# Message passing on one core: weights products moved in front of a wait, gathers paced by outer products, sums gathered by groups

## The chip, the cores and the metric

The kernel runs on one core of a Trainium2 chip. A core has a matrix engine (TensorE, PE in the profile; PEld is its loading of weights), a vector engine (VectorE, DVE), an engine for activations and copies (ScalarE, ACT), a general engine that also writes the descriptors of indirect transfers (GpSimd, POOL), and a queue that only issues transfers (SyncE, SP). They run side by side and meet at semaphores. The metric is the device time of one whole execution in microseconds; lower is better.

## The reference, cut to what matters

```
edge_mats = (bond_features @ W_bond + b_bond).reshape(-1, 32, 32)   # 400000 edges, 16 features each
h = atom_features                                                   # 12500 nodes x 32
for _ in range(4):
    msg = jnp.einsum('eij,ej->ei', edge_mats, h[nbr])
    agg = jax.ops.segment_sum(msg, dst, num_segments=n_atoms)
    h = _gru_cell(agg, h, W_ih, W_hh, b_ih, b_hh)
```

A layer norm and a relu stand ahead of it, the result is added to x, and a second, cheaper graph layer follows (weighted sums over the same edges). The change is in the loop of four steps.

## The kernel before

Edges are first sorted by the node that they are summed into and written to a table in HBM, in records of 21 floats: 16 bond features and a one (`K1 = 17` factors), the number of the other node, its weight and places. That is done by lines 530 to 870. Then comes the loop of four steps that the change is in, and after it the second layer (lines 1400 to 1700).

A step handles 3232 tiles of 128 edges. An iteration takes `J3 = 16` tiles, a group is `GI = 2` iterations, so that a step has 202 iterations in `NGR = 101` groups. Groups take turns with two sets of buffers (`b` is 0 or 1). The hardware loop at `Fori(1, NGR // 2)` holds two groups; the first two groups and the last of a step stand outside it, with `past` at 0, 1 and 2 for "no group lies behind", "one does", "two do".

What happens to one iteration:

- SyncE loads its records (`rec`, counted by `rec3_loaded`).
- GpSimd issues 16 indirect gathers, one for each tile, which fetch the 32 values of h of 128 edges each (`h_rows<-h_table,rec`, L1121). Each of them adds 16 to the semaphore `s_hg` of its buffer (`h_gathered`) when it has landed. There are four buffers.
- VectorE spreads the rows over four quarters (`spread_h`, L1167, tile `h_by_quarter`) when all 16 have landed, and multiplies the 17 factors with a mask of chunks (`make_a`, L1159, `a_masked`). Both have two buffers, and both wait until the outer products of the iteration two before are done.
- TensorE makes 16 outer products (L1307, `outer`), two of them in a turn of a ring of two PSUM buffers: `NB = 8` turns. Each turn adds 1 to `s_t` (`outer_in_psum`), which starts at 16.
- ScalarE copies each turn to SBUF (L1353, `outer_sums`), which frees the PSUM buffer.

For each group, TensorE then multiplies the copied sums of the group before with the 17 blocks of weights (`weigh`, L1275, result `msg_psum`: "weights products"). VectorE runs a scan over the result (L1176), TensorE transposes it (`turn_scan`, L1292), ScalarE copies and stores it in `chunk_sums`. A small count of degrees rides along (L1188, L1190, L1284, L1196).

When all groups of a step are done, GpSimd gathers the sum of each node's last chunk: 98 indirect gathers of 128 nodes (L1131, `outer_sums<-chunk_sums,last_chunk`). They are used in `NG = 14` groups of `GB = 7`, each with a semaphore of its own (`s_g[g]`, `sums_gathered`). For each such group VectorE adds what crosses quarters (`aggregate`, L1232 to L1236), TensorE transposes (L1321) and multiplies with the gate weights (L1327), ScalarE copies (L1364) and applies sigmoid and tanh (L1368, L1370), VectorE makes the new h (`update`, L1247 to L1252), and SyncE stores it. The next step's gathers wait for all stores.

Every engine runs its own instructions in the order in which they are written. Two places set the order around the change. On TensorE, each of the 16 turns of a group is followed by one weights product of the group before (the last by two). On GpSimd, three kinds of wait stand among the gathers: at the first of an iteration (`u == 0`) for the outer products of the iteration two before, and for the landing of all gathers of the iteration before; at the ninth (`u == HALF`) for the landing of the eight just issued.

Of the kernel before, what the change touches and what calls it, by code (L numbers as in the profile page):

```python
# [40 lines left out]
J3 = 16  # L41
GI = 2
TU = 4
RB = 4
GB = 7
# [6 lines left out]
K1 = 17  # L52
# [40 lines left out]
def gnn_program(nc, x, src, dst, attr, weight, w_bond, b_bond, w_ih, w_hh, b_ih, b_hh, out):  # L93
# [26 lines left out]
    USES = ((NGR + 1) // 2, NGR // 2)  # L120
# [18 lines left out]
    with outer:  # L139
# [42 lines left out]
        def hold(engine):  # L182

            engine.sem_inc(s_seen, 1)  # L184
# [692 lines left out]
        with lay:  # L877
# [116 lines left out]
            s_hg = [sem(f"h_gathered{j}") for j in range(RB)]  # L994
# [30 lines left out]
            NB = J3 // GPB  # L1025
            RING = 2
            HALF = J3 // 2
            KC = K1 * CPT
            with ExitStack() as c7:
                sb, pb = alloc(c7)  # L1030
# [67 lines left out]
                @block.gpsimd  # L1098
                def _(pool):
                    def step(s):  # L1100
                        pool.wait_ge(s_hw, s * (16 * NG))
                        hold(pool)

                        def group(n0, ng, b, i, g, past):
                            for j in range(GI):
                                r = b * GI + j
                                pool.wait_ge(s_rec[r], (s * USES[b] + i) * 16 + 16)
                                pool.wait_ge(s_hb, n0 + j + 1)
                                hold(pool)
                                for u in range(J3):  # L1110
                                    if u == 0 and past:
                                        pool.wait_ge(s_t, n0 * NB + (j * NB + NB))
                                        hold(pool)
                                    if u == 0 and (j or past):
                                        other = b * GI if j else (1 - b) * GI + GI - 1
                                        pool.wait_ge(s_hg[other], (s * USES[b if j else 1 - b] + i) * (16 * J3) + (16 * J3 if j or b else 0))
                                        hold(pool)
                                    if u == HALF:
                                        pool.wait_ge(s_hg[r], (s * USES[b] + i) * (16 * J3) + 16 * u)
                                        hold(pool)  # L1120
                                    pool.indirect_dma_start(  # L1121
                                        out=hb[r][:, u, :], out_offset=None, in_=ht,
                                        in_offset=bass.IndirectOffsetOnAxis(ap=rec[r][:, u, W_DST:W_DST + 1].bitcast(I32), axis=0)
                                    ).then_inc(s_hg[r], 16)
                        groups_of_step(pool, s, group)
                        for b in range(2):
                            pool.wait_ge(s_st[b], s * (16 * TU * USES[b]) + 16 * TU * USES[b])
                        hold(pool)
                        for g in range(NG):
                            for h in range(g * GB, (g + 1) * GB):  # L1130
                                pool.indirect_dma_start(  # L1131
                                    out=sums[:, h, :], out_offset=None, in_=st,
                                    in_offset=bass.IndirectOffsetOnAxis(ap=last_chunk[:, h:h + 1], axis=0)).then_inc(s_g[g], 16)
                    nsteps(pool, step)
# [128 lines left out]
                def _(pe):  # L1263
# [5 lines left out]
                    def step(s):  # L1269
# [24 lines left out]

                        def group(n0, ng, b, i, g_, past):
                            for j in range(GI):
                                pe.wait_ge(s_a, n0 + (j + RB + 1))
                                pe.wait_ge(s_hb, n0 + (j + RB + 1))
                                for g in range(NB):
                                    if g == NB // 2 and j == 1 and past == 2:  # L1300
                                        pe.wait_ge(s_dd, s * CS + g_)
                                        turn_scan(ng - 2, b)
                                    if g == NB - 2 and j == 0 and past == 2:
                                        count_dst(ng - 2, g_)
                                    pe.wait_ge(s_ts, n0 * NB + (j * NB + g + 1))
                                    for u in range(GPB):
                                        last = pe.matmul(pt[g % RING][:, u, 0:KC], hq[j][:, g * GPB + u, :, :].rearrange("p q d -> p (q d)"),  # L1307
                                                         am[j][:, g * GPB + u, :, :].rearrange("p k c -> p (k c)"), start=True, stop=True)
                                    last.then_inc(s_t, 1)
                                    if past:  # L1310
                                        k = j * NB + g
                                        weigh(ng - 1, 1 - b, n0 * NB + RING, k, k + 1 if k < GI * NB - 1 else K1)
                        groups_of_step(pe, s, group)
                        turn_scan(s * NGR + NGR - 2, 1)
                        weigh(s * NGR + NGR - 1, 0, s * (IT3 * NB) + IT3 * NB + RING, 0, K1)
# [398 lines left out]
```

## Time and profile before

| | |
|---|---|
| time before, median of 3 runs | 32319.07 us (32286.0 to 32350.53) |
| the profiled execution's own time | 32274.89 us |
| its span, first to last instruction | 32273.3 us |
| mean granted TensorE clock | 0.740 of full speed |
| busy: PE 56%, DVE 38%, ACT 20%, POOL 60% of the span | |
| gathers of h (L1121) | 12928, in four steps |

The four steps lie between about 6170 us and 27060 us. No engine is busy all the time on the average over the span. Which of them sets the pace is to be read inside a step, from what each waits for.

### The profile page before, as it was taken

To read this page: it belongs to the slowest core of one execution; us is meant where nothing else is said; L and a number is where in the kernel's file an instruction comes from. 1 tells how busy PE (TensorE), PEld (TensorE's weight loads), DVE (VectorE), ACT (ScalarE), POOL (GpSimd) and SP (SyncE) were. 2 spreads that over 40 slices of the span, in tenths; PEclk is the share of its full clock that TensorE was granted. 3 is DMA by queue.
4 is the path that set the end of the run, shared out by engine and by line. 5 is a ranking of instruction groups with operands and counts; after the bars stand their busy time and mean duration, and the time that the engine had idled before them with its cause. 6 is when DMAs were issued, how large, how long until landed. Compare 5 with 4: busy or idle time off the path is not lost. (4 is left out here: it accounts for less than half of the span.)

```text
span 32273.3 us, 273443 instructions
## 1 busy us (share of the span) xinstructions
PE 18163.8 (56%) x73252; PEld 11524.0 (36%) x73253; DVE 12351.7 (38%) x18995; ACT 6409.3 (20%) x11838; POOL 19241.6 (60%) x19883
## 2 busy tenths in 40 slices
PE   5555555477777667777757777766777772000004
PEld 4333333244444344444434444434444441000003
DVE  7666666433333333333333333333333332111113
ACT  4222222222222122222212222212222221000000
POOL 2555555566666556666656666655666665777772
PEclk5666666688888778888878888878888885555555
DMA  2222222211111111111111111111111111222224
GB/s 92 86 91 86 86 87 87 52 28 29 28 29 28 25 26 29 28 29 28 29 23 28 29 28 29 28 25 28 28 28 29 28 29 35 55 55 55 55 55 124
DMA packets 2423091, 1449.77 MB, mean 45 GB/s; under 512 B 1772221, under 2 KB 2253002, under 8 KB 2404167
## 3 DMA queue, kind: packets, MB, share of 16 engines
q1 hardware_dynamic: 720484, 980.18, 10.3%
q0 software_dynamic: 635936, 335.84, 6.8%
q10 hardware_dynamic: 1066560, 132.51, 2.7%
q8 instruction: 40, 0.66, 0.0%
q14 instruction: 71, 0.58, 0.0%
HBM read 1035.83 MB, written 411.12 MB: 45 GB/s over the span
## 5 line engine op out<-in xcount | busy, mean ns | idle before, releaser
L1121 POOL DMA_INDIRECT h_rows<-h_table,rec x12928 | 12228.0, 946 | 7885.5 <-issue 4696.2
L1307 PE MATMUL outer<-a_masked,h_by_quarter 128*128 128x272 f32 x25856 | 8241.9, 448 | 5999.7 <-DVE h_by_quarter L1167 5999.7
L1307 PEld LDWEIGHTS outer<-a_masked,h_by_quarter 128*128 128x128 f32 x25856 | 5505.4, 219 | 10098.4 <-issue 8975.2
L1275 PE MATMUL msg_psum<-outer_sums,w_bond_blocks 128*128 128x512 f32 x13736 | 7635.7, 645 | 0.0
L1353 ACT COPY outer_sums<-outer 128x544 f32<-128x544 f32 x6464 | 3957.8, 612 | 15777.1 <-PE outer L1307 12265.0
L868 POOL DMA_INDIRECT edges_by_node<-row,place x3125 | 3001.3, 960 | 2555.3 <-DVE row L792 1144.4
L1607 POOL DMA_INDIRECT messages_by_bucket<-ms,ix x3232 | 3423.2, 1059 | 1145.4 <-issue 1120.8
L1159 DVE TENSOR_TENSOR a_masked<-rec,gates 128x4352 f32<-128x4352 f32 x808 | 3781.7, 4680 | 21.8 <-DMA rec<-edges_by_node 21.8
L1167 DVE TENSOR_TENSOR h_by_quarter<-h_rows,gates 128x2048 f32<-128x2048 f32 x808 | 1848.8, 2288 | 4477.3 <-DMA h_rows<-h_table,rec 4368.5
L1275 PEld LDWEIGHTS msg_psum<-outer_sums,w_bond_blocks 128*128 128x128 f32 x13736 | 2893.1, 211 | 882.6 <-issue 222.0
L1176 DVE TENSOR_TENSOR_SCAN scan<-carry_flags,scan,msg_psum 128x512 f32<-128x512 f32 x404 | 517.1, 1280 | 5633.8 <-issue 3475.5
L654 PE MATMUL nextf<-o_hi,o_lo 128*128 128x98 bf16 x3125 | 535.9, 246 | 2263.9 <-ACT next_free L709 1317.6
L661 PE MATMUL plook<-next_free,ot_f 128*128 128x98 f32 x6250 | 1452.3, 371 | 0.6
L1582 PE MATMUL pgt<-ident_f,gl 128*128 128x128 f32 x404 | 109.5, 426 | 2219.7 <-DMA gl<-g_by_chunk 1961.1
L654 PEld LDWEIGHTS nextf<-o_hi,o_lo 128*128 128x128 bf16 x3125 | 337.7, 122 | 2701.6 <-issue 2659.3
L1588 PE MATMUL pgb<-ident_f,gsp_by_chunk_of_tile 128*128 128x128 f32 x404 | 109.8, 427 | 2033.6 <-DVE gsp_by_chunk_of_tile L1512 1273.6
L661 PEld LDWEIGHTS plook<-next_free,ot_f 128*128 128x128 f32 x6250 | 1220.7, 267 | 30.9 <-issue 2.1
L1196 DVE TENSOR_TENSOR node_d<-node_d,scan_t_psum 128x98 f32<-128x98 f32 x396 | 102.6, 259 | 2847.1 <-PE scan_t_psum L1284 1507.5
L1521 DVE COPY weights_psum<-rec 128x16 f32<-128x16 f32 x202 | 39.0, 193 | 2918.6 <-DMA messages_by_bucket<-ms,ix 2424.2
L709 ACT COPY next_free<-nextf 128x98 f32<-128x98 f32 x1875 | 445.0, 237 | 3492.0 <-remote 2516.0
L827 DVE SCALAR_TENSOR_TENSOR junk<-key_row,key_f,constants_psum 128x128 bf16<-128x128 f32 (+1 forms) x3125 | 1050.1, 396 | 2.2 <-DMA key_row<-source_keys 2.2
L644 PE MATMUL nextb<-o_bd,ones_b 128*128 128x490 bf16 x2496 | 966.2, 531 | 0.0
(273 smaller groups left out, 12568.7 us busy)
## 6 DMA issues: line engine op xcount, KB each, us to landing
h_rows<-h_table,rec POOLq DMA_INDIRECT x12928
key_row<-source_keys SPq DMA_DIRECT2D x125, 1600.0 KB
rec<-edges_by_node SPq DMA_DIRECT2D x1010, 168.0 KB
carry_flags<-carry_flags SPq DMA_DIRECT2D x505, 256.0 KB
chunk_sums<-scan_t ACTq DMA_DIRECT2D x1616, 64.0 KB
low_key_row<-source_low_keys SPq DMA_DIRECT2D x126, 800.0 KB
mr<-messages_by_bucket SPq DMA_DIRECT2D x220, 392.0 KB, 3.1
messages_by_bucket<-zeros SPq DMA_DIRECT2D x125, 689.5 KB
```

Of the source, the lines that this page charges most:

```text
L644: pe.matmul(nextb[:, 0:SW], ones_b[:], dst_tiles(was + r, S), start=False, stop=False, skip_group_check=True)
L654: last = pe.matmul(nextf[:, 0:HB], o_lo[b][:, s * S + j, :], o_hi[b][:, s * S + j, :], start=False, stop=False, skip_group_check=True)
L661: last = pe.matmul(plook[(b + s) % 2][:, j * HB:(j + 1) * HB], ot_f[b][:, s * S + j, :], nfs[k][:], start=True, stop=True, skip_group_chec ...
L827: last = dve.scalar_tensor_tensor(out=junk[j][:, 0:m, :], in0=by_tile[:, u - m + 1:u + 1, :], scalar=key_f[b][:, u:u + 1], in1=pcon[:, 3 - ...
L868: pool.indirect_dma_start(out=r3, out_offset=bass.IndirectOffsetOnAxis(ap=place[b][:, u:u + 1], axis=0), in_=row[b][:, u, :], in_offset=No ...
L1121: pool.indirect_dma_start(out=hb[r][:, u, :], out_offset=None, in_=ht, in_offset=bass.IndirectOffsetOnAxis(ap=rec[r][:, u, W_DST:W_DST + 1 ...
L1159: dve.tensor_tensor(am[j][:], rec[r][:, :, 0:K1].unsqueeze(3).broadcast_to([P, J3, K1, CPT]), mask_ps.unsqueeze(1).unsqueeze(1).broadcast_ ...
L1167: dve.tensor_tensor(hq[j][:], hb[r][:].unsqueeze(2).broadcast_to([P, J3, NQ, D]), quarter_ps.unsqueeze(1).unsqueeze(3).broadcast_to([P, J3 ...
L1275: last = pe.matmul(pm[:, 0:GW], wb[:, k, :], ts[b][:, k, :], start=(k == 0), stop=(k == K1 - 1))
L1307: last = pe.matmul(pt[g % RING][:, u, 0:KC], hq[j][:, g * GPB + u, :, :].rearrange("p q d -> p (q d)"), am[j][:, g * GPB + u, :, :].rearra ...
L1353: act.copy(ts[b][:, :, at:at + w].rearrange("p k (u c) -> p u k c", c=CPT), pt[g % RING][:, :, 0:KC].rearrange("p u (k c) -> p u k c", k=K ...
L1607: pool.indirect_dma_start(out=m2_all, out_offset=bass.IndirectOffsetOnAxis(ap=ix[r][:, u:u + 1], axis=0), in_=ms[r][:, u, :], in_offset=No ...
```

## The change

Three edits, all in the loop of four steps.

- TensorE (`group`): the weights products of the group before no longer follow the turns of outer products one by one. Eight of them stand ahead of the first iteration's wait for `a_made` and `h_spread`, nine ahead of the second's. The outer products of an iteration then follow each other, with the small count or the transposes between two of them as before.
- GpSimd (gathers of h): both waits for landings are gone. At the first gather of an iteration only the wait for the outer products of the iteration two before is left (and those for the records and for the free buffer). At the eleventh (`u == LATER`, 10) there is a new wait, for four of the eight turns of the iteration just before.
- GpSimd (sums): before each group of seven gathers but the first, it waits until the seven before have landed.

```diff
+            LATER = HALF + 2
...
-                                    if u == 0 and past:
-                                        pool.wait_ge(s_t, n0 * NB + (j * NB + NB))
-                                        hold(pool)
-                                    if u == 0 and (j or past):
-                                        other = b * GI if j else (1 - b) * GI + GI - 1
-                                        pool.wait_ge(s_hg[other], (s * USES[b if j else 1 - b] + i) * (16 * J3) + (16 * J3 if j or b else 0))
-                                        hold(pool)
-                                    if u == HALF:
-                                        pool.wait_ge(s_hg[r], (s * USES[b] + i) * (16 * J3) + 16 * u)
+                                    if u in (0, LATER) and past:
+                                        pool.wait_ge(s_t, n0 * NB + (j * NB + NB + (HALF // GPB if u else 0)))
                                         hold(pool)
...
                         for g in range(NG):
+                            if g:
+                                pool.wait_ge(s_g[g - 1], s * (16 * GB) + 16 * GB)
+                                hold(pool)
...
                             for j in range(GI):
+                                if past:
+                                    weigh(ng - 1, 1 - b, n0 * NB + RING, K1 * j // GI, K1 * (j + 1) // GI)
                                 pe.wait_ge(s_a, n0 + (j + RB + 1))
...
                                     last.then_inc(s_t, 1)
-                                    if past:
-                                        k = j * NB + g
-                                        weigh(ng - 1, 1 - b, n0 * NB + RING, k, k + 1 if k < GI * NB - 1 else K1)
```

How the instructions stand on TensorE, at the head of the hardware loop. Before (`outer` are the outer products, `msg_psum` the weights products; the waits of an instruction stand behind it):

```order
L1305 ISA [waits h_spread,a_made]
L1307 MATMUL outer<-a_masked,h_by_quarter 128x272 [waits outer_copied]
L1307 MATMUL outer<-a_masked,h_by_quarter 128x272
L1272 REGISTER_ALU
L1273 ISA [waits outer_copied]
L1275 MATMUL msg_psum<-outer_sums,w_bond_blocks 128x512 [waits scanned]
L1307 MATMUL outer<-a_masked,h_by_quarter 128x272 [waits outer_copied]
L1307 MATMUL outer<-a_masked,h_by_quarter 128x272
L1275 MATMUL msg_psum<-outer_sums,w_bond_blocks 128x512
L1305 REGISTER_ALU
```

And now, at the same place:

```order
L1270 ISA [waits outer_copied]
L1272 MATMUL msg_psum<-outer_sums,w_bond_blocks 128x512 [waits scanned]
L1272 MATMUL msg_psum<-outer_sums,w_bond_blocks 128x512 x7
L1296 REGISTER_ALU
L1304 REGISTER_ALU [waits h_spread,a_made]
L1306 MATMUL outer<-a_masked,h_by_quarter 128x272 [waits outer_copied]
L1306 MATMUL outer<-a_masked,h_by_quarter 128x272
L1306 MATMUL outer<-a_masked,h_by_quarter 128x272 [waits outer_copied]
L1306 MATMUL outer<-a_masked,h_by_quarter 128x272
```

Eight weights products have moved from between the outer products to ahead of the wait for `h_spread`.

On GpSimd, one iteration of the hardware loop (buffer 3). Before:

```order
L1108 REGISTER_ALU [waits rec3_loaded3]
L1112 REGISTER_ALU [waits h_spread]
L1116 REGISTER_ALU [waits outer_in_psum]
L1121 DMA h_rows<-h_table,rec_3 128x32 [waits h_gathered2]
L1121 DMA h_rows<-h_table,rec_3 128x32 x7
L1121 DMA h_rows<-h_table,rec_3 128x32 [waits h_gathered3]
L1121 DMA h_rows<-h_table,rec_3 128x32 x7
```

And now:

```order
L1109 REGISTER_ALU [waits rec3_loaded3]
L1113 REGISTER_ALU [waits h_spread]
L1115 DMA h_rows<-h_table,rec_3 128x32 [waits outer_in_psum]
L1115 DMA h_rows<-h_table,rec_3 128x32 x9
L1113 REGISTER_ALU
L1115 DMA h_rows<-h_table,rec_3 128x32 [waits outer_in_psum]
L1115 DMA h_rows<-h_table,rec_3 128x32 x5
```

Both waits for `h_gathered` are gone, and the second wait has moved from the ninth gather to the eleventh and looks at the outer products.

## Rows read from the trace of the kernel before

**Rows 1.** The page's costliest groups: busy and mean, then idle before and releaser.

```profile
L1121 POOL DMA_INDIRECT h_rows<-h_table,rec x12928 | 12228.0, 946 | 7885.5 <-issue 4696.2
...
L1353 ACT COPY outer_sums<-outer 128x544 f32<-128x544 f32 x6464 | 3957.8, 612 | 15777.1 <-PE outer L1307 12265.0
...
L868 POOL DMA_INDIRECT edges_by_node<-row,place x3125 | 3001.3, 960 | 2555.3 <-DVE row L792 1144.4
L1607 POOL DMA_INDIRECT messages_by_bucket<-ms,ix x3232 | 3423.2, 1059 | 1145.4 <-issue 1120.8
L1159 DVE TENSOR_TENSOR a_masked<-rec,gates 128x4352 f32<-128x4352 f32 x808 | 3781.7, 4680 | 21.8 <-DMA rec<-edges_by_node 21.8
```

**Rows 2.** Timeline of GpSimd: start, duration; idle in brackets. The second step's ends.

```profile
11392.40 0.94 POOL L1121 DMA_INDIRECT h_rows<-h_table,rec  x1 [92.46 <-issue]
...
16345.27 0.96 POOL L1121 DMA_INDIRECT h_rows<-h_table,rec  x1 [0.31 <-issue]
```

**Rows 3.** Timeline of GpSimd inside the second step.

```profile
15001.81 0.94 POOL L1121 DMA_INDIRECT h_rows<-h_table,rec  x1 [1.48 <-issue]
...
15021.12 0.94 POOL L1121 DMA_INDIRECT h_rows<-h_table,rec  x1 [0.30 <-issue]
15024.30 0.94 POOL L1121 DMA_INDIRECT h_rows<-h_table,rec  x1 [2.24 <-DMA h_rows<-h_table,rec]
...
15033.06 0.95 POOL L1121 DMA_INDIRECT h_rows<-h_table,rec  x1 [0.31 <-issue]
15036.22 0.95 POOL L1121 DMA_INDIRECT h_rows<-h_table,rec  x1 [2.21 <-DMA h_rows<-h_table,rec]
...
15048.32 0.94 POOL L1121 DMA_INDIRECT h_rows<-h_table,rec  x1 [2.40 <-DMA h_rows<-h_table,rec]
...
15097.67 0.94 POOL L1121 DMA_INDIRECT h_rows<-h_table,rec  x1 [4.08 <-DMA h_rows<-h_table,rec]
```

**Rows 4.** Timeline of the other engines in the same iteration.

```profile
15023.54 2.29 DVE L1167 TENSOR_TENSOR h_by_quarter<-h_rows,gates 128x2048 f32<-128x2048 f32 x1 [8.38 <-DMA h_rows<-h_table,rec]
...
15025.75 4.68 DVE L1159 TENSOR_TENSOR a_masked<-rec,gates 128x4352 f32<-128x4352 f32 x1
...
15026.07 2.18 PE L1307 MATMUL outer<-a_masked,h_by_quarter 128*128 128x272 f32 x4 [7.59 <-DVE h_by_quarter L1167]
...
15041.86 1.88 PE L1275 MATMUL msg_psum<-outer_sums,w_bond_blocks 128*128 128x512 f32 x4
```

**Rows 5.** Timeline where outer products, or weights products, follow each other alone.

```profile
11154.12 14.76 PE L1275 MATMUL msg_psum<-outer_sums,w_bond_blocks 128*128 128x512 f32 x34
...
11441.82 9.74 PE L1307 MATMUL outer<-a_masked,h_by_quarter 128*128 128x272 f32 x32 [14.13 <-DVE h_by_quarter L1167]
...
11447.82 0.61 ACT L1353 COPY outer_sums<-outer 128x544 f32<-128x544 f32 x1 [0.30 <-issue]
```

**Rows 6.** Granted clock of one stretch (PEclk is the third number from the end).

```profile
11400.00:16100.00 4700.00, 3332.43 (x10448) 2060.81 (x10448) 1662.04 (x947) 980.98 (x1621) 2900.28 (x3067) 0.85 0.16 28
```

**Rows 7.** The gathers of sums, first step: durations, first and last start.

```profile
L1131 POOL DMA_INDIRECT outer_sums<-chunk_sums,last_chunk x98: 942/947/1141, 11176.1 to 11299.0; - x98
```

**Rows 8.** Timeline of that stretch.

```profile
11192.58 3.36 PE L1327 MATMUL gates<-w_gru,h_by_quarter 66*128 66x128 f32 x14 [1.05 <-ACT h_by_quarter L1365]
...
11209.87 0.54 ACT L1368 ACTIVATE h_by_quarter<-gates 128x448 f32<-128x448 f32 x1 [16.03 <-remote]
...
11299.00 0.95 POOL L1131 DMA_INDIRECT outer_sums<-chunk_sums,last_chunk  x1 [0.30 <-issue]
11314.18 0.55 ACT L1368 ACTIVATE h_by_quarter<-gates 128x448 f32<-128x448 f32 x1 [24.95 <-remote]
...
11372.97 0.39 DVE L1232 TENSOR_TENSOR agg_h_one<-outer_sums,has_edges 128x224 f32<-128x224 f32 x1
```

**Rows 9.** Who waited for whom: us in total, times, longest. Sorting, then one step.

```profile
ACT next_free L709 <- remote: 2465.8, 486, 16.7
...
ACT outer_sums L1353 <- PE outer L1307: 2883.8, 1067, 32.5
```

## The prediction

> **What bounds the kernel now.** I read first the page's costliest groups, then the timeline of GpSimd inside a step, then that of the other engines beside it. The groups alone mislead: GpSimd is busy for 12228 us with the gathers of h and idle for 7885 us before them [rows 1]. The timeline shows what that idle time is. A gather starts 1.25 us after the one before (8.76 us from 15024.30 to 15033.06 for seven), but after every eighth there is a hole of 2.2 to 2.4 us instead of 0.30 [rows 3]: the eight must have landed before the ninth is issued. In the same iteration TensorE sat idle for 7.59 us until VectorE had spread h, and VectorE for 8.38 us until the gathers had landed [rows 4]. So nobody makes GpSimd wait but its own landings, and everybody waits for GpSimd: its stream sets the pace of all 808 iterations. The second step's 3232 gathers start between 11392.40 and 16345.27 us, 4952.87 us for 3231 intervals, or 24.53 us for the 16 of an iteration [rows 2]. In the sums at a step's end it is otherwise. The 98 gathers take only 122.9 us [rows 7], yet the next step's first gather comes at 11392.40, 216.3 us after the first of them. There ScalarE's sigmoid starts at 11209.87, though TensorE's gate products started at 11192.58 and take 3.36 us: 13.9 us late, and the profile names no releaser on the core ("remote") [rows 8].
>
> **The change part by part.** *Waits for landings gone.* An iteration of gathers alone is 16 x 1.251 = 20.02 us. Once in 80 gathers there is a hole of 1.48 us that no wait explains [rows 3]; it stays, and costs 1.18 / 5 = 0.24 us an iteration. That gives 20.26 us against 24.53: the two landing waits and their longer cases (4.08 us in one row [rows 3]) were worth 4.27 us. A gather that is issued without a look at the one before costs the same, as the 98 sums show (median 947 ns, 1.267 us apart) [rows 7].
>
> *What is late next.* The new waits look at outer products. Count from the start of an iteration's stream: its last gather starts at 18.8, VectorE starts to spread 2.42 us later (15021.12 to 15023.54), TensorE starts its outer products 2.53 us after that (15023.54 to 15026.07) [rows 3, 4], at 23.7. Where outer products stood alone, ScalarE began to copy the fourth turn 6.0 us after their start (11441.82 to 11447.82) [rows 5], so the fourth turn is done by 29.7. GpSimd comes to the eleventh gather of the next iteration at 20.3 + 12.5 = 32.8. It finds the wait fulfilled, with 3.1 us to spare. The wait at the first gather looks at an iteration further back and has more. Behind either wait only gathers are queued, so a wait that holds costs its length once.
>
> *Weights products moved.* They cost 14.76 / 17 = 0.868 us each, an iteration's 8.5 of them 7.4 us. Eight turns of outer products alone take 9.74 us, their slow start included [rows 5]. With about 0.6 us for the count or the transposes the sum is 17.7 us. Interleaved, the same work went from 15026.07 to 15043.74, also 17.7 us [rows 4]. The work is the same; what moves is where it lies. Now 7.4 us of it fill the wait for h, and the outer products, for which GpSimd waits, end 8 us after the spread instead of 17. Without this edit three weights products would stand among the first four turns, 3 x 0.868 = 2.6 us on the 6.0, and use up most of the 3.1 us, so the edit is cover for the second. TensorE's 17.7 us fit into 20.3 with 2.6 to spare; ScalarE's eight copies of 0.61 us and VectorE's mask of 4.68 us [rows 1] fit by far. The first weights product of a group waits for the last copy (0.7 us) and for a scan that VectorE can now do earlier. I take 0.14 us an iteration for late landings that reach TensorE, so 20.4 us. Saved: 4.13 x 202 = 834 us a step, 3336 us in all.
>
> *End of a step.* The last nine weights products now stand ahead of the last spread, so the tail behind it is shorter by some 7.5 us: 30 us in four steps.
>
> *Sums by groups.* The new wait costs a hole of 1.9 us above the usual 0.30 for each of 13 groups, 25 us. A group comes each 7 x 1.25 + 1.92 = 10.7 us; the last has landed at 13 x 10.7 + 7.5 + 2.4 = 149 us. From the last aggregate (11372.97) to the next step's first gather (11392.40) took 19.4 us [rows 2, 8]. So 168 us against 216.3: 48 us less, 192 in all, if the late sigmoids go with the unbroken stream. If they stay, it is 25 us more for each step, 100 in all. The pattern speaks for the first: no such delay was named in a step's loop, where every eight gathers are followed by a hole [rows 9], and after the last gather (11299.00) one more sigmoid was late, at 11314.18, and none after it [rows 8].
>
> *The sum.* 32274.89 - 3336 - 192 - 30 = 28717 us against the profiled execution's own time. The median of the runs shown is 44 us above that execution; I add it and say **28760 us**.
>
> *A rule that speaks against it.* VectorE's mask runs for 4.68 us of each iteration beside the gathers, and the gathers started beside it keep their 0.94 to 0.95 us [rows 3, 4]. The Trainium skill ("DMA: Bandwidth & Descriptors", section "SWDGE vs HWDGE vs iDMA") says that GpSimd writes its descriptors to rings in SBUF, and that VectorE locks it out of there in some of its modes. By that rule a denser stream would meet VectorE more often and could be held for up to the mask's 4.68 us, which would eat the whole gain; by the row it is not held at all, and I take the row.
>
> **The rivals.** (a) *The stream gets slower or TensorE takes over.* The scatters of the second layer, issued beside other transfers, take 1059 ns each where those of the sorting take 960 [rows 1]. At 1.36 us a gather an iteration would be 22.0 us, 1.6 more: 30,050 us. TensorE is the other candidate: it had 0.85 of the full clock in this stretch [rows 6], and its start of an iteration ran at half (2.18 us for the first turn [rows 4], against 9.74 / 8 on the average). With 4 us more of that its chain is 21.7 us: 29,800 us. For it: only 2.6 us of slack. Against: its idle time gets shorter, not longer. Up to 23.5 us, so 29,500 to 31,300.
>
> (b) *TensorE's signals come late under an unbroken stream.* Slower than before. In the sums a stream of 16 us was enough for a signal to be 13.9 us late, and in the sorting ScalarE waited 2466 us in 486 such cases with no releaser named [rows 8, 9]. In the steps' loop, ScalarE's 1067 waits were for TensorE's own matmuls [rows 9], but there no stream ran longer than 10 us. The change takes these holes away. If one such delay hits the first four turns of an iteration, it takes the slack of 3.1 us and adds 10.8 us to it: 31.2 us, 808 x 10.8 = 8730 more, 37,500 us. It decides from 4.13 us an iteration on, less than one delay in two iterations; when it holds, GpSimd's own new waits break the stream, which would limit it. Against: more than a thousand waits in one step's loop without one of that kind, where the sorting has hundreds. So something else than the stream alone must be needed.
>
> (c) *Nothing gained.* The new waits hold GpSimd for as long as the old. That takes 7.4 us on a path with 3.1 to spare: 32,300 us. Nothing in the rows asks for it.
>
> **How the numbers follow.** The forecast with 20.3 to 20.9 us an iteration has 0.62, its own range 28,500 to 29,150. (a) has 0.16, (b) 0.18, (c) 0.04. The range of 8 in 10 goes from 28,450 (no late landings, all of the sums' gain) to 32,350, which takes in the forecast, (a) and (c) and leaves out (b). What a measurement can tell from no change here is 0.2%, 65 us. Faster: 0.62 + 0.16 = 0.78. Within: 0.03, of (c). Slower: 0.18 and the rest of (c), 0.19.
>
> **What would show it.** In the profile after: gathers 1.25 us apart with no hole after the eighth or at an iteration's start, GpSimd's group idle near 0.31 us per gather; 20.3 to 20.9 us an iteration; the wait of TensorE for the spread down from 7.6 to 2 to 3 us; eight weights products ahead of each such wait; holes of 2.2 us after each seventh gather of sums, sigmoids within 0.1 us of the gate products, 168 us from the first sum to the next step. Wrong would be: "remote" in ScalarE's waits inside the loop (b), GpSimd idle at the eleventh gather (b or c), gathers longer than 0.95 us, or TensorE without a wait for the spread (a).

## The result, and the profile after

The changed kernel takes 32935.92 us (median; 32901.64 to 32953.74), the kernel before 32322.59 us on the same chip: a ratio of 1.0192, 95% interval 1.0181 to 1.0203. It is 1.9% slower. Forecast were 28,760 us and a range to 32,350.

The page's costliest groups of the kernel after (busy, mean | idle before, releaser), against [rows 1]:

```profile
L1115 POOL DMA_INDIRECT h_rows<-h_table,rec x12928 | 12229.0, 946 | 8548.2 <-PE outer L1306 4324.0
...
L1349 ACT COPY outer_sums<-outer 128x544 f32<-128x544 f32 x6464 | 3904.3, 613 | 16676.5 <-remote 8882.8
```

The timeline of the kernel after: the sums of the first step, the second step's first gather, two iterations in it, its last gather (start, duration; idle and releaser in brackets). It answers to [rows 2 to 5] and [rows 8].

```profile
11422.51 3.35 PE L1323 MATMUL gates<-w_gru,h_by_quarter 66*128 66x128 f32 x14 [1.05 <-issue]
...
11425.90 0.54 ACT L1364 ACTIVATE h_by_quarter<-gates 128x448 f32<-128x448 f32 x1 [2.14 <-issue]
...
11436.78 0.54 ACT L1364 ACTIVATE h_by_quarter<-gates 128x448 f32<-128x448 f32 x1 [3.44 <-PE gates L1323]
...
11576.11 0.95 POOL L1115 DMA_INDIRECT h_rows<-h_table,rec  x1 [21.36 <-issue]
...
15027.41 2.00 PE L1306 MATMUL outer<-a_masked,h_by_quarter 128*128 128x272 f32 x8
...
15032.72 0.95 POOL L1115 DMA_INDIRECT h_rows<-h_table,rec  x1 [0.30 <-issue]
15035.81 1.35 ACT L1349 COPY outer_sums<-outer 128x544 f32<-128x544 f32 x2 [15.00 <-remote]
...
15036.47 6.42 PE L1306 MATMUL outer<-a_masked,h_by_quarter 128*128 128x272 f32 x16 [7.06 <-ACT outer_sums L1349]
...
15041.25 0.95 POOL L1115 DMA_INDIRECT h_rows<-h_table,rec  x1 [7.59 <-PE outer L1306]
...
15053.83 0.61 ACT L1349 COPY outer_sums<-outer 128x544 f32<-128x544 f32 x1 [8.03 <-issue]
...
15060.01 0.95 POOL L1115 DMA_INDIRECT h_rows<-h_table,rec  x1 [0.30 <-issue]
15061.30 0.61 ACT L1349 COPY outer_sums<-outer 128x544 f32<-128x544 f32 x1 [6.86 <-remote]
...
15064.96 0.95 POOL L1115 DMA_INDIRECT h_rows<-h_table,rec  x1 [4.00 <-PE outer L1306]
...
16741.80 0.96 POOL L1115 DMA_INDIRECT h_rows<-h_table,rec  x1 [0.30 <-issue]
```

The reader is to see three things. The holes after every eighth gather are gone: from 15041.25 to 15060.01 sixteen gathers start 1.25 us apart. In their place stands one hole an iteration, at the eleventh gather (7.59 us, 4.00 us), where GpSimd waits for outer products. And TensorE had issued two turns of outer products at 15027.41, 2.00 us of work, but ScalarE copies the first of them at 15035.81, and the profile names nobody on the core as its releaser. TensorE has no third PSUM buffer and stands still for 7.06 us. This is the rule in the second step and no single case: in at least 98% of its iterations one of the first four turns or more is copied over 1.5 us after its last matmul, in the kernel before in none.

Waits of the kernel after in the second step (us in total, times, longest), against [rows 9], where ScalarE's waits had TensorE's own matmuls as their releaser:

```profile
DVE h_by_quarter L1164 <- DMA h_rows<-h_table,rec: 2163.5, 194, 20.2
ACT outer_sums L1349 <- remote: 2160.7, 281, 17.7
ACT outer_sums L1349 <- PE outer L1306: 1353.8, 814, 10.4
POOL h_rows L1115 <- PE outer L1306: 1086.1, 187, 10.3
```

Where the time came from, by the starts of gathers. A step's gathers take 5171.9, 5165.7, 5172.3 and 5187.5 us (before: 4958.8, 4952.9, 4955.3, 4953.2), 877 us more in four steps; 25.6 us an iteration instead of 24.5. From a step's last gather to the next step's first are 207 us instead of 264; with what follows the last step's last gather (56 us less) that is 226 us less. The stages ahead of the loop, which the change leaves alone, take 27 us more. Together 678 us, as much as the two profiled executions differ by (spans 32951.7 and 32273.3 us). TensorE's granted clock in the step is 0.85 in both kernels (third number from the end, against [rows 6]), so the clock has no part in it:

```profile
11600.00:16700.00 5100.00, 3593.58 (x10918) 2155.34 (x10918) 1731.41 (x988) 1010.12 (x1690) 3015.82 (x3189) 0.85 0.15 27
```

### The profile page after: what moved, and what is told of

Read it like the earlier page. It is cut to its first block and busy times, and to the rows that moved or that the text cites. A ratio compares the mean times of both kernels' runs of the same rounds, so it can differ in the third digit from the quotient of the medians.

```text
span 32951.7 us, 272479 instructions
## 1 busy us (share of the span) xinstructions
PE 18574.1 (56%) x73252; PEld 11514.7 (35%) x73253; DVE 12323.4 (37%) x18995; ACT 6360.1 (19%) x11838; POOL 19252.0 (58%) x19883
## 5 line engine op out<-in xcount | busy, mean ns | idle before, releaser
L1306 PE MATMUL outer<-a_masked,h_by_quarter 128*128 128x272 f32 x25856 | 8417.2, 481 | 6074.2 <-ACT outer_sums L1349 3068.6
L1306 PEld LDWEIGHTS outer<-a_masked,h_by_quarter 128*128 128x128 f32 x25856 | 5728.4, 234 | 8618.9 <-issue 3845.7
L1272 PE MATMUL msg_psum<-outer_sums,w_bond_blocks 128*128 128x512 f32 x13736 | 6078.7, 596 | 321.7 <-issue 240.2
L1272 PEld LDWEIGHTS msg_psum<-outer_sums,w_bond_blocks 128*128 128x128 f32 x13736 | 2581.7, 190 | 3434.4 <-issue 3402.8
L839 DVE TENSOR_TENSOR slots_times_bucket<-plook,o_hi 128x490 f32<-128x490 f32 x625 | 413.6, 662 | 1470.6 <-remote 1441.9
```

The costliest lines, as they stand in the source:

```text
L1272: last = pe.matmul(pm[:, 0:GW], wb[:, k, :], ts[b][:, k, :], start=(k == 0), stop=(k == K1 - 1))
```

## The experiments

Every kernel was timed beside the kernel before on the same chip; ratios are to it. "Late" is ScalarE's wait for outer products with no releaser named, in 4000 us inside the second step (1703.4 us in 222 cases in the changed kernel, none before).

The chips differ in a stage that no experiment but e13, e15 and e16 touches. On the chip of e5, e6, e7 and e9 the kernel before takes 31,679 us, on the others 32,205 to 32,323 us; in the sorting an iteration of 25 scatters takes 39.4 to 40.2 us there and 44 to 45 us elsewhere where its code is the same. So kernels of different chips are compared here by their ratios and by the us of an iteration in the steps, and not by their times.

### Which of the three edits costs

**e1**, GpSimd's old waits back into the changed kernel:

```diff
-                                    if u in (0, LATER) and past:
-                                        pool.wait_ge(s_t, n0 * NB + (j * NB + NB + (HALF // GPB if u else 0)))
+                                    if u == 0 and past:
+                                        pool.wait_ge(s_t, n0 * NB + (j * NB + NB))
...
+                                    if u == 0 and (j or past):
...
+                                        pool.wait_ge(s_hg[other], (s * USES[b if j else 1 - b] + i) * (16 * J3) + (16 * J3 if j or b else 0))
...
+                                    if u == HALF:
+                                        pool.wait_ge(s_hg[r], (s * USES[b] + i) * (16 * J3) + 16 * u)
```

> The changed kernel with the old waits of GpSimd (all landed at the first gather, eight landed at the ninth, the outer products two iterations back); TensorE's new order and the sums by groups stay. Theory S (an unbroken stream of gathers makes TensorE's signals late, and after some 12 us of stream it decides): streams are 8 gathers again, so no copy of outer sums waits for a releaser that is not named, an iteration takes 24.5 us, and what is left is the gain of the sums and the tail, 185 to 230 us: 32,090 to 32,150 us. Theory O (TensorE's new order, eight or nine weights products and then outer products in a ring of two without anything between, is slow by itself): an iteration stays over 25 us, 32,700 or more, and the late copies stay.

Measured: 32497.4 us, ratio 1.0092 (1.0075 to 1.0109), 25.03 us an iteration.

```profile
POOL h_rows L1122 <- DMA h_rows<-h_table,rec: 826.7, 301, 5.0
...
ACT outer_sums L1356 <- remote: 15.1, 14, 3.5
```

**e2**, TensorE's old order back into the changed kernel:

```diff
-                                if past:
-                                    weigh(ng - 1, 1 - b, n0 * NB + RING, K1 * j // GI, K1 * (j + 1) // GI)
...
+                                    if past:
+                                        k = j * NB + g
+                                        weigh(ng - 1, 1 - b, n0 * NB + RING, k, k + 1 if k < GI * NB - 1 else K1)
```

> The changed kernel with TensorE's old order (one weights product after each turn); GpSimd's new waits and the sums by groups stay. Theory S: late signals as in the changed kernel, more instructions stand in front of the fourth turn, so 25.6 us an iteration or more: 32,900 to 34,500 us. Theory O: the late copies go with the order; an iteration is bound by the fourth turn, 6.0 + 2.6 us after the start, against 9.1 of room, so 20.4 to 21 us: 28,700 to 29,300 us.

Measured: 31585.0 us, ratio 0.9815 (0.9799 to 0.9831), 23.8 us an iteration.

```profile
ACT outer_sums L1350 <- remote: 807.4, 179, 15.0
...
POOL h_rows L1115 <- PE outer L1304: 369.1, 105, 7.7
```

**e3**, the sums by groups alone, in the kernel before:

```diff
+                            if g:
+                                pool.wait_ge(s_g[g - 1], s * (16 * GB) + 16 * GB)
+                                hold(pool)
```

> The kernel before with one edit: a group of seven sums waits until the seven before have landed. If the late sigmoids of the sums' stage come from the unbroken stream of 98 gathers: first sum to next step's first gather 170 us instead of 216, 46 us less in each of four steps, 32,140 us (0.57% less). If they have another cause: 13 holes of 1.8 us for nothing, some 25 us a step more, 32,420 us.

Measured: 32032.66 us, ratio 0.9948 (0.9932 to 0.9965); from the first sum to the next step's first gather 169.8 us (11168.6 to 11338.4).

**e4**, one of the two landing waits back into the changed kernel:

```diff
+                                    if u == 0 and (j or past):
+                                        other = b * GI if j else (1 - b) * GI + GI - 1
+                                        pool.wait_ge(s_hg[other], (s * USES[b if j else 1 - b] + i) * (16 * J3) + (16 * J3 if j or b else 0))
```

> The changed kernel with one landing wait back, at the first gather of an iteration (its hole is about 2.2 us); the stream between pauses is 16 gathers, 20 us. Theory S: what counts is the length of the stream and not whether landings are waited for; late copies stay for turns that end 12 us or more after a stream's start, 24.5 to 26.5 us an iteration, 32,050 to 33,600 us. Rival L (the queue of transfers must be empty once in an iteration, nothing else): late copies go, 20.3 + 1.9 us an iteration, 30,200 to 30,500 us.

Measured: 32041.79 us, ratio 0.9952 (0.9935 to 0.9969), 24.4 us an iteration, late 1178.6 us in 234 cases.

What follows. Both theories were half right, and my expectation for e2 was wrong in its time under either. GpSimd's new waits by themselves, with the sums by groups, make the kernel faster (e2), though they bring late signals. Rival L is out: in e4 all gathers of an iteration have landed before the next begins, and the late copies stay. TensorE's new order costs 1.4% beside the old waits (1.0092 against 0.9948) and 3.8% beside the new ones (1.0192 against 0.9815, two chips). Where it costs with the old waits can be read in e1. Only 14 copies are late there. But at the ninth gather of even iterations (the first of a group) the mean gap between gathers is 5.2 us instead of 3.1 in e3. It is over 4.5 us in 98% of the groups, and in none of e3. At the first gather of odd iterations it is 3.1 us instead of 4.0. The two together make the 0.6 us an iteration (25.03 against 24.43). The timeline of e1 at such a place:

```profile
15034.05 0.57 SPq L1083 DMA_DIRECT2D carry_flags<-carry_flags  x1
...
15036.49 0.95 POOL L1122 DMA_INDIRECT h_rows<-h_table,rec  x1 [0.30 <-issue]
15036.60 2.15 SPq L1081 DMA_DIRECT2D rec<-edges_by_node  x2
15041.18 0.95 POOL L1122 DMA_INDIRECT h_rows<-h_table,rec  x1 [3.75 <-DMA h_rows<-h_table,rec]
```

VectorE's scan and spread release the flags (256 KB) and two records (168 KB each), and with TensorE's new order they start in the 4 us ahead of the ninth gather, whose wait looks at landings. In e3 most of the same transfers start between the fifteenth gather of the even iteration and the first of the odd one, where its longer gap of 4.0 us is. That they make the landing late is read from this coincidence in both kernels; e10 below is the test of it.

### How long a pause must be, and whether landings matter

The next kernels are the kernel before with sums by groups (e3, 24.42 us an iteration), with its landing waits replaced:

```diff
-                                    if u == 0 and (j or past):
...
-                                        pool.wait_ge(s_hg[other], (s * USES[b if j else 1 - b] + i) * (16 * J3) + (16 * J3 if j or b else 0))
+                                    if u in (0, HALF):
+                                        pool.wait_ge(s_rest, 2 * (n0 + j) + (1 if u else 0) + 1)
                                         hold(pool)
-                                    if u == HALF:
-                                        pool.wait_ge(s_hg[r], (s * USES[b] + i) * (16 * J3) + 16 * u)
...
+                                        pool.memset(rest[:], 0.0).then_inc(s_rest, 1)
```

The wait ahead of the fill is for the fill before it; e6 and e11 have it twice. The tile `rest` has 1024 floats a partition in e5 and e6, 512 in e9, 700 in e11. In e7 the landing waits stay and only move.

**e5**, one fill.

> All four kernels here are the kernel before with its sums by groups (32,033 us, 24.42 us an iteration) and other pauses in GpSimd's stream of gathers. Here GpSimd waits for no landing; ahead of the first and of the ninth gather it fills 1024 floats a partition of an unused tile, some 0.93 us by the fill of 3200 floats in 2.76 us, where the landing waits are holes of 1.9. Theory P (the stream only has to be broken, for however short): no late copies, 20.26 + 2 x 1.0 = 22.3 us an iteration, 30,300 us. Theory Q (a pause must be long enough for TensorE's signals to get through, about as long as a landing): late copies come, 23.7 us an iteration or more, 31,500 or more.

**e9**, one fill of half the size.

> As the one with one fill, with 512 floats a partition, some 0.5 us in each of the two places. Theory P: 21.3 us an iteration, 29,500 us. Theory Q: later copies than with the longer fill, 23.7 us or more, 31,500 or more.

**e6**, two fills.

> The same with two such fills in each of the two places, 1.9 us, as long as a landing wait. Theory S (what counts is the time in which no gather is issued): no late copies, 24.1 us an iteration or somewhat less, since nothing makes these pauses longer, 31,800 us. Rival L (the landings have to be waited for): late copies, 25 us an iteration or more, 32,500. Rival B (TensorE's signals are held by any work of GpSimd): the same, 32,500 or more.

**e11**, two shorter fills.

> Two fills of 700 floats in each place, a pause of 1.38 us between 0.82 (which made it 8.3% slower) and 1.92 (1.5% faster). If 1.4 us are enough: no late copies, 20.26 + 2 x 1.38 = 23.0 us an iteration, 4.2% under the kernel before. If the pause must be as long as 1.9: late copies and a hole at every group, 24 to 27 us an iteration, 1.5 to 7% over the one with two full fills.

Measured (pause: the gap between gathers at the ninth, less 1.25; e11 ran on another chip than the other three):

| | pause, us | us an iteration | late, us (cases) | ratio to before |
|---|---|---|---|---|
| e9 | 0.40 | 26.9 to 27.6 | 1341.1 (215) | 1.0706 (1.0685 to 1.0728) |
| e5 | 0.82 | 27.8 | 1176.2 (183) | 1.0827 (1.0809 to 1.0845) |
| e11 | 1.38 | 23.8 | 251.8 (72) | 0.9772 (0.9755 to 0.9788) |
| e6 | 1.92 | 24.1 | 20.7 (8) | 0.9845 (0.9829 to 0.9862) |

The timeline of e6 shows what such a pause is, and that no landing is waited for:

```profile
13004.71 0.95 POOL L1125 DMA_INDIRECT h_rows<-h_table,rec  x1 [0.30 <-issue]
13005.66 0.97 POOL L1121 MEMSET rest<- 128x1024 f32 x1
13006.78 0.95 POOL L1124 MEMSET rest<- 128x1024 f32 x1 [0.15 <-POOL rest L1121]
13007.89 0.95 POOL L1125 DMA_INDIRECT h_rows<-h_table,rec  x1 [0.15 <-issue]
```

The timeline of e5, copies around two of its pauses:

```profile
15033.93 0.97 POOL L1121 MEMSET rest<- 128x1024 f32 x1
...
15041.84 0.61 ACT L1357 COPY outer_sums<-outer 128x544 f32<-128x544 f32 x1 [12.32 <-remote]
...
15054.55 0.61 ACT L1357 COPY outer_sums<-outer 128x544 f32<-128x544 f32 x1 [12.09 <-remote]
```

Two fills, in which GpSimd is busy but issues no gather, do what the landing waits did. So it is neither the landing nor the engine's idleness that lets TensorE's signals through, but some time without a gather. 0.8 us are not enough: in e5 copies that ScalarE waited 12 us for follow each other across its pauses, and GpSimd waits for outer products at each group's start (a mean gap of 14.6 us there), which is worse than the changed kernel. 1.38 us are enough for a gain and not for prompt signals: 72 copies are late and an iteration takes 23.8 us, between the two cases of the expectation for e11.

**e7**, landing waits three times in two iterations:

```diff
-                                    if u == 0 and (j or past):
+                                    if u == 0 and j == 0 and past:
...
-                                    if u == HALF:
+                                    if u == (5 if j else 11):
```

> Landing waits as in the kernel before, but three in two iterations, ahead of the first and the twelfth gather of the even and of the sixth of the odd one: streams of 11, 10 and 11 gathers, 13.8 us. Theory S with its start at 12 us or more: only a few copies are late, 20.26 + 1.5 x 2.2 = 23.5 us, 31,290 us. If it starts at 10 us or grows evenly with the length: 24 to 25 us an iteration, 31,700 to 32,500.

Measured: 31072.67 us, ratio 0.9817 (0.98 to 0.9835), 23.8 to 23.9 us, late 623.2 us in 188 cases.

**e12**, the same places with two full fills in place of the landing waits.

> Two fills of 1024 floats (1.92 us) in three places of two iterations, streams of 11, 10 and 11 gathers. Nothing late: 20.26 + 1.5 x 1.92 = 23.1 us, 3.9% under the kernel before. As late as with landing waits in the same places (0.6 us over their sum): 23.7 us, 2.4% under it. If a pause that does not wait for landings is the weaker the longer the stream: 24.1 us or more, no better than two pauses an iteration.

Measured: 31880.17 us, ratio 0.9875 (0.9859 to 0.9892), 24.2 us, late 442.4 us in 128 cases. Streams of 11 are late already; what they save in pauses they give back in part.

### TensorE's order without landing waits, and the same cause in sorting

**e10**, e6 with TensorE's new order (the diff of the change).

> The kernel with pauses of two fills (24.08 us an iteration, 1.5% under the kernel before), and TensorE's new order. With landing waits the new order cost 0.6 us an iteration, all of it in landings that came 2 us late at the ninth gather of even iterations. Theory C (TensorE's order only moves transfers, those that the scan releases, onto gathers whose landing is waited for): here no landing is waited for by GpSimd, so the order costs nothing, 24.1 us, the same time within 0.3%. Theory O (the order is slow by itself): 24.6 us or more, 1.3% over the kernel with the old order.

Measured: 31680.26 us, ratio 0.9814 (0.9797 to 0.983), 23.96 us an iteration, late 53.6 us in 24 cases. With no landing wait and nearly no late signal the new order costs nothing (e6: 24.1 us), although the flags and records start at the same gathers as in e1 and the gap at the ninth stays at 3.17 us: theory C holds, and the order is not slow by itself.

**e13**, e3 with more pauses in the sorting stage:

```diff
-                            if u in (8, 16):
+                            if u in (5, 10, 15, 20):
```

> The kernel before with sums by groups, and in the sorting stage the 25 scatters of an iteration wait for landings after each 5 instead of after 8 and 16. If the late signals of TensorE in sorting (ScalarE waits 2466 us with no releaser named, 44 us an iteration) come from streams of 8 and 9 and set its time: they go, an iteration of 125 takes 39 to 41 us, bound by GpSimd's 25 x 1.26 + 4 x 1.9, 400 to 600 us less, 1.8 to 2.4% under the kernel before together with the 0.5% of the sums. If they are off the path: 0.5% under it. If the two more waits bind: over it by up to 1%.

Measured: 31632.8 us, ratio 0.9796 (0.978 to 0.9812). The sorting's last scatter starts at 5676.0 us, in the kernel before at 6081.0 and in e3 at 6098.6. Waits in the first 5000 us of sorting, of the kernel before and of e13:

```profile
ACT next_free L709 <- remote: 2284.5, 451, 16.7
```

```profile
POOL edges_by_node L868 <- DMA edges_by_node<-row,place: 1286.3, 490, 6.0
...
ACT next_free L709 <- remote: 137.2, 115, 4.4
```

Code that the change doesn't touch gets 1.5% of the kernel's time back from two more waits (0.9796 against 0.9948, two chips): an iteration of sorting takes 40.8 us instead of 44. The late signals go with it. That they had set the stage's time is not shown: on the chip of e6 an iteration of sorting takes 39.4 us with the old waits, although ScalarE waits there for late signals in 464 cases for 2096 us.

### Time or number of instructions

**e14**, the changed kernel without 15 of the 17 weights products (these are not computed):

```diff
-                            for k in range(k0, k1):
+                            for k in [k for k in range(k0, k1) if k in (0, K1 - 1)]:
```

> The changed kernel with 2 of the 17 weights products of a group left out of nothing else: 15 are not computed, so a group has 60 instructions less on TensorE (matmuls and weight loads) of some 230. Theory N (in a stream TensorE uses up something that each of its instructions takes a piece of, and that comes back only in pauses): outer products that end 12 to 20 us after a stream's start have some 55 instead of 80 to 90 such instructions behind them; most of them are not late, waits of ScalarE with no releaser named fall from 1700 us in 4000 to under 300, 20.4 to 21.5 us an iteration, 11 to 13% under the kernel before. Theory T (what counts is the time since the stream began): the same turns are late as in the changed kernel, over 95% of those that end 14 us or more after the start, over 1200 us in 4000, 24.5 us or more an iteration.

Measured: 31293.93 us, ratio 0.9695 (0.9679 to 0.9711), 23.5 to 23.7 us an iteration.

```profile
ACT outer_sums L1349 <- remote: 1475.8, 296, 15.0
```

By its own numbers theory N failed: a quarter of TensorE's instructions gone, and late signals nearly as before. But theory T's number failed too. To compare the kernels turn by turn, call a copy late if it began over 1.5 us after its turn's last matmul, and let a stream begin at the first gather after a pause of 0.6 us or more above the usual gap. Of turns that ended 14 to 16 us after their stream's start all 142 were late in the changed kernel, 34 of 112 here. By the matmuls and weight loads behind a turn since its stream's start the two are nearer: with 60 to 79 of them 149 of 168 turns were late in the changed kernel and 221 of 254 here; but here 110 of 199 with 50 to 59 were late too.

**e17** and **e18** leave the streams at 8 gathers (e3) and give TensorE more instructions, four and two small products ahead of each turn:

```diff
+                                    for _ in range(4):
+                                        pe.matmul(pt[g % RING][:, 0, 0:8], ident_b[:], ident_b[:, 0:8], start=True, stop=True)
```

> The kernel before with its sums by groups (streams of 8 gathers, 10 us, with landing waits), and ahead of each turn of outer products four small extra products of TensorE (128x128 weights, 8 columns, into the same PSUM columns, overwritten after): 32 matmuls and 32 weight loads more an iteration, of 0.07 us each by the bf16 loads of the count, some 2.5 to 5 us on TensorE, which sits idle for 7.6. Theory N (the number of TensorE's instructions in a stream): a stream now holds some 75 of them, and late copies come though it is no longer than before: over 300 us in 4000 of ScalarE waiting with no releaser named, 25 to 28 us an iteration, 2 to 10% over the kernel before. Theory T (the time since the stream began): none late, 24.4 to 24.9 us, between 0.5% under and 1.5% over.

> The same with two small products a turn, 32 instructions more an iteration, some 61 in a stream. Theory N: a few late copies, 20 to 200 us in 4000, 24.4 to 25.2 us an iteration. Theory T: none, 24.4 to 24.6 us, 0.5% under the kernel before.

Measured: e17 31920.84 us, ratio 0.9871 (0.9855 to 0.9888), 24.2 us an iteration; e18 31886.71 us, ratio 0.9867 (0.9851 to 0.9884), 24.3 us. Waits of e17:

```profile
ACT outer_sums L1358 <- remote: 354.0, 123, 5.9
```

e18 has 90.2 us in 39 cases, e3 none. The streams are as short as in the kernel before, and signals are late: the number of TensorE's instructions counts. At equal time it shows most plainly: of turns that ended 8 to 10 us after their stream's start 71 of 210 were late in e17, none of 182 in e3. By the same count of copies, 1 of 746 turns with fewer than 50 matmuls and weight loads behind it since the stream's start was late in e17, 15% of those with 50 to 69, 26% of those with 70 to 79 and 79% of those with 80 or more. In e18 it is none below 60, 9% between 60 and 69, and 19 of 30 above. In e3 only one turn has 60 or more. The expected loss of time did not come: both kernels are faster than e3. Their landing waits are shorter (334.7 us in 4000 in e17, 556.4 in e3). In e17 many of the records start only behind the first gather of the odd iteration, and the gap there is 3.35 us where e3 has 3.96, which fits what e1 shows; it was not tried apart.

### The parts together

**e15** is e10 and e13 in one, **e16** the same with fills of 700 floats (1.38 us).

> A whole kernel from the parts: pauses of two fills (1.92 us), TensorE's new order, sums by groups (these three: 0.9814 of the kernel before), and sorting in fives (0.9796 with the sums by groups alone, which are 0.9948). If the parts add up: 0.9814 x 0.9796 / 0.9948 = 0.966, 31,200 us where the kernel before takes 32,290.

> The same with pauses of 1.38 us. With TensorE's old order such pauses gave 23.8 us an iteration, since every second iteration waited 2 us more at a group's end. Theory T: late copies as there, the new order makes them dearer as in the changed kernel: 24 us or more an iteration, no better than the one with 1.92 us. Theory N: the new order has its weights products ahead of the outer products, so a group's last turns are done earlier; 23.0 to 23.5 us an iteration, 1.5 to 2.5% under the one with 1.92 us.

Measured: e15 31188.26 us, ratio 0.9664 (0.9648 to 0.9681), as the sum of the parts says. e16 30858.06 us, ratio 0.9566 (0.955 to 0.9582), 23.4 to 23.7 us an iteration, late 482.2 us in 180 cases in spite of that. That is 1.0% under e15, where theory T had no gain and theory N 1.5 to 2.5%. It is 4.3% faster than the kernel before and 6.1% faster than the changed one (by the two ratios).

## Why the prediction was wrong, point by point

- *What bounds the kernel.* Right as to whom everybody waits for: GpSimd's stream. Wrong in what the holes were. I read them as pure cost of a look at landings. They were also what kept TensorE's signals prompt: with no landing wait, but pauses of the same length, e6 gains 1% over e3, not 10%.
- *Waits for landings gone.* The arithmetic held: gathers are 1.25 us apart and nothing else slows them, 946 ns each. The 4.27 us went as forecast; 5.4 us came back at the eleventh gather.
- *What is late next.* **This step failed.** "It finds the wait fulfilled, with 3.1 us to spare": the fourth turn is not done at 29.7. Its term of 6.0 us, from the start of the outer products to the copy of the fourth turn, measures 12.0 us in the mean of even and 13.1 of odd iterations of the second step. The first two turns' matmuls end 1.1 and 2.0 us after that start, but their copies begin 4.1 and 8.5 us after it (even iterations; 6.4 and 9.2 in odd ones), and the third and fourth turn can't be issued before those copies have freed the PSUM buffers. The fourth ends at 42.6 (42.1) us from the iteration's first gather; GpSimd comes to the next iteration's eleventh at 39.2 (37.2) and issues it at 43.7 (43.4). The 6.0 us [rows 5] were measured at a step's head, where the fourth turn has 32 matmuls and weight loads behind it since its stream's start; in the changed kernel turns become late from about 60 on.
- *Weights products moved.* I took the work to be the same and the place a gain. Without late signals that is so (e10 against e6: nothing lost). With landing waits it costs 0.6 us an iteration, by the gaps through transfers (e1), with late signals 1.8 us (25.6 against 23.8 in e2). Why so much in the latter is only argued: two turns fill the PSUM buffers, and in the new order TensorE has nothing to do until the late signal is through, while the old order has weights products between turns.
- *End of a step.* From the last gather to the first sum 36.9 us instead of 47, 10 us a step where 7.5 were forecast: the direction was right, the term a little small.
- *Sums by groups.* Right: 169.9 us against a forecast of 168. Sigmoids follow the gate products without delay (11425.90 and 11436.78). e3 shows it apart, 0.52% against a forecast of 0.6%.
- *The rivals.* (b) is what happened, and its sentence that GpSimd's own new waits would limit it too. It had 0.18 and a price of 10.8 us an iteration. Such a delay did hit the first four turns in nearly every iteration, but GpSimd's wait broke the stream, and the net was 1.1 us. So the rival had the mechanism and was 10 times too dear. What I held against it, that in a step's loop of before not one delay was to be seen, was true and proved nothing: hardly any turn there had 60 instructions behind it in its stream. Of 1067 waits none had tested it. (a) did not happen: gathers 946 ns, TensorE waiting. Nor (c) as described: the new waits hold for longer than the old, for another reason.
- *The rule set against the forecast.* No gather was held: the denser stream's take 946 ns on the average, as before. Whether the mask runs in one of the modes that the rule speaks of, no run here shows.

Still open: what it is in the chip that TensorE's instructions use up and that only time without a gather gives back, whether the signal alone or the work too is late (the matmuls' ends in the trace are modelled), and where late ones begin: at 30 to 50 instructions in sorting, at 50 to 60 in e14, at 60 in e18 and in the changed kernel. Neither the number nor the time fits all. A rival that no run here can exclude is the recording itself: each of these executions has its span and granted clock on record, so none tells whether the writing of TensorE's records takes part.

## What to carry to other kernels

A wait that looks superfluous can be doing something for an engine that it does not name. Before removing waits in a stream of indirect transfers, look through the whole trace for waits without a releaser on the core, and ask in which streams they stand, how long those are, and how many instructions TensorE issues in them; a stage that has none may just not have been tested. Then try the shortest pause and the longest stream as a series (here 1.4 us after 8 gathers was best of four), since too short a pause can be worse than a full wait.

## What of the hardware was unexpected

- Pauses of 0.4 and of 0.8 us after each 8 gathers made the kernel 7 to 8% slower; with 1.4 us it was 2.3% faster.
- A fill on GpSimd works as such a pause as well as a wait does: 1.92 us of it, 8 late copies in 4000 us.
- 32 matmuls and 32 weight loads more in an iteration of 24.4 us, in TensorE's idle time, cost nothing that could be measured; the kernel with them was 0.8% faster than without (0.9871 against 0.9948, two chips), though they made signals late.
